# Second routing run in output-order tiles of 128 rows, threaded through the sixteen chunks of the attention

**Profile.** The page is one execution under the profiler, slowest core; times in us unless marked ns, Lnnn a source line. Parts: engine busy times, 40 slices in busy tenths (PEclk is TensorE's granted clock), DMA queues, the critical chain, the costliest instruction groups (busy, mean ns, idle before and its releaser), DMA issues.

```text
span 825.9 us, 18791 instructions
## 1 busy us (share of the span) xinstructions
PE 624.2 (76%) x4430; PEld 532.9 (65%) x4431; DVE 460.5 (56%) x1652; ACT 440.0 (53%) x1585; POOL 387.1 (47%) x529
## 2 busy tenths in 40 slices
PE   3788850039999999346899984999967760899993
PEld 2567650039999999323445544999966760899993
DVE  4478753017777777599803453343446754355552
ACT  2456641028999999224633334577734440566662
POOL 4047777738888888666300000000003774366663
PEclk9755555559999999768999995899985555899998
DMA  6701112113333332344200116222121223333330
GB/s 238 219 31 54 52 57 77 54 52 94 94 90 90 90 90 81 115 156 134 68 22 19 49 51 214 75 74 68 49 102 46 100 103 123 105 107 106 98 97 9
DMA packets 64387, 73.38 MB, mean 89 GB/s; under 512 B 11605, under 2 KB 51289, under 8 KB 64085
## 3 DMA queue, kind: packets, MB, share of 16 engines
q1 hardware_dynamic: 53636, 49.53, 20.0%
q0 software_dynamic: 10704, 23.33, 8.3%
HBM read 40.14 MB, written 33.13 MB: 89 GB/s over the span
## 4 chain that ended last, share of the span: by engine, by line
PE 56%; POOL 14%; DVE 10%; issue 9%; ACT 4%; DMA 3%; SPq 1%; DVEq 0%; POOLq 0%; ACTq 0%
PE ps L1005 16%; POOL expert_slots L555 11%; PE ps L1021 10%; PE ps L1163 7%; PE ps L1145 4%; PE ps L933 2%; PE ps L1092 2%; PE ps L997 2%; PE ps L905 2%; PE ps L947 2%; DVE stat L1191 2%; PE ps L1094 1%; ACT catB L650 1%; PE ps L1126 1%; DVE X L1485 1%
## 5 line engine op out<-in xcount | busy, mean ns | idle before, releaser
L1005 PE MATMUL ps<-xT,uT 128*128 128x128 f32 x1288 | 174.1, 279 | 0.4
L1005 PEld LDWEIGHTS ps<-xT,uT 128*128 128x128 f32 x1288 | 159.6, 195 | 2.9 <-issue 2.6
L555 POOL DMA_INDIRECT expert_slots<-catB,pos x42 | 40.8, 972 | 230.9 <-DVE pos L1349 219.7
L581 POOL DMA_INDIRECT expert_results<-O,dest x105 | 109.3, 1041 | 29.8 <-issue 25.2
L997 PE MATMUL ps<-ident,XB 128*128 128x128 f32 x161 | 44.9, 279 | 70.0 <-DMA XB<-expert_slots 70.0
L1424 DVE SCALAR_TENSOR_TENSOR hid<-ps,uT,gate 128x128 f32<-128x128 f32 x210 | 63.9, 346 | 49.7 <-ACT gate L749 48.7
L555 POOL DMA_INDIRECT expert_slots<-travel,pos x63 | 60.9, 966 | 55.5 <-DVE pos L1349 36.9
L732 ACT ACTIVATE xT<-ps 128x128 f32<-128x128 f32 x161 | 45.5, 283 | 74.7 <-PE ps L997 63.6
L875 ACT ACTIVATE gram_dn<-ps 128x128 f32<-128x128 f32 x256 | 66.3, 323 | 35.4 <-PE ps L1149 35.4
L755 ACT ACTIVATE hid<-ps,uT 128x128 f32<-128x128 f32 x224 | 63.9, 368 | 33.6 <-PE ps L1005 33.6
L585 POOL DMA_INDIRECT out<-O,dest x56 | 56.1, 1001 | 42.2 <-POOL dest L566 25.5
(11 more groups left out here) (250 smaller groups left out, 1282.0 us busy)
## 6 DMA issues: line engine op xcount, KB each, us to landing
XB<-expert_slots SPq DMA_DIRECT2D x56, 130.0 KB
XB<-expert_slots SPq DMA_DIRECT2D x105, 66.0 KB
travel<-expert_results SPq DMA_DIRECT2D x14, 448.0 KB, 4.1
travel<-attention_x SPq DMA_DIRECT2D x32, 98.0 KB
travel<-attention_xf SPq DMA_DIRECT2D x32, 98.0 KB
gu_y<-in_wtab SPq DMA_DIRECT2D x1, 3088.0 KB, 16.7
X<-in_x SPq DMA_DIRECT2D x1, 2688.0 KB, 9.2
gu_y<-in_wtab SPq DMA_DIRECT2D x1, 2064.0 KB, 9.6
```

What stands on the lines that cost most here:

```text
L555: po.indirect_dma_start(out=slots[r], out_offset=bass.IndirectOffsetOnAxis(ap=pos[t][:, k, n:n + 1], axis=0), in_=TG[r][t][k][:, n, :], in ...
L581: po.indirect_dma_start(out=results, out_offset=bass.IndirectOffsetOnAxis(ap=dest[u][:, 0:1], axis=0), in_=O[u % OUT_SLOTS][:, :], in_offs ...
L1005: ins = mm(ps[2 + u % 4][:, c * BLK:(c + 1) * BLK], WB[u % W_SLOTS][:, c * P:(c + 1) * P], xT[u % 2][:, :], start=True, stop=True)
```

**Starting point.**

| what | value |
|---|---|
| time, median of 3 runs | 827.96 us (826.14 to 828.88) |
| the profiled execution's own time / its span | 827.63 us / 825.9 us |
| mean granted TensorE clock over the span | 0.824 of full |
| busy over the span: PE / DVE / ACT / POOL | 76% / 56% / 53% / 47% |
| first relu of a gram matrix starts (ACT L875) | 508.5 us |
| relu with its column sum (ACT L875, x256): activate / read accumulator, mean | 323 ns / 256 ns |
| VectorE scaling of both maps, 784 columns (L1559, x16), mean | 1521 ns |
| GpSimd multiply of 896 columns, contiguous (L621), mean | 1682 ns |
| GpSimd indirect DMA of one tile (L555, from catB), mean | 972 ns |
| first / last indirect DMA of the second routing run starts | 629.7 / 693.7 us |

**Task.**

```python
# x: [128 images, 128 channels, 7, 7] float32; 128*49 = 6272 tokens of 128 channels
x = x + class_conv(_ln_c(x))
t = tokens(x); t = t + experts_top2(_ln_t(t)); x = images(t)      # 8 experts, first routing run
f = _ln_c(x)
xf  = cbr(concat(four dilated branches of f))                     # feature map, [128, 128, 49]
a1, a2 = _attn(xf), _attn(f)       # per image: normalise, relu(a a^T) [128x128], divide by column sums
x = x + cbr(f + a1 @ xf + a2 @ xf, w6)                            # 1x1 convolution w6, relu
t = tokens(x)
n = _ln_t(t)
p = softmax(n @ Ws + bs)                                          # second routing run
t = t + experts_top1(n, argmax(p)) * max(p)                       # 8 experts, width 512
```

**Change tried.** The second routing run no longer follows the attention but is threaded through it, chunk by chunk. The attention's sum goes into Z (the memory of X) in image order, so 128 neighbouring columns of Z are 128 consecutive output rows; 8 images give 392 of them, which is 3 tiles. Two chunks make a batch of 6 tiles (the last has 7), 8 batches in all. The residual is stored to DRAM ahead of it (the new transfers of tokens_d) and loaded back by batch. VectorE scales the first map's features alone and GpSimd the second map's; GpSimd then sends up to three or four tiles a step. PSUM banks 5, 6 and 7 go to the routing, so the products of all chunks share bank 4. The rows of the routing live in four homes outside catB, three of 6 tiles and one of 7. The loops over chunks are unrolled.

```diff
+BATCHES = CHUNKS // 2
+HALF_TILES = 3
@@ SyncE
+                sp.wait_ge(c_add, g + 1)
+                sp.dma_start(group(tokens_d, g), group(X, g)).then_inc(s_saved, 16)
...
+            sp.wait_ge(s_saved, 16 * GROUPS)
+            for k in range(ROW_SLOTS):
+                load_residual(k)
+            for c in range(2, CHUNKS):
+                load_att(c)
+                if c % 2 == 0 and c // 2 - 1 >= ROW_SLOTS:
+                    load_residual(c // 2 - 1)
+            load_residual(BATCHES - 1)
             sp.wait_ge(a_app, CHUNKS)
             sp.dma_start(dn_1, wdown1).then_inc(s_wts3, 16)
@@ GpSimd
-            send(1)
+            for c in range(STEPS + 1):
+                if c < CHUNKS:
+                    scale_second(c)
+                for h, lag in ((0, 5), (1, 6)):
+                    k = batch_at(c, lag)
+                    if k is not None:
+                        send_half(k, h)
@@ ScalarE
-            over_chunks(act, relu_step)
-            route(1)
+            def step(c):
+                new, ready, turned_k, chosen = (batch_at(c, lag) for lag in (2, 3, 4, 5))
+                if c < CHUNKS:
+                    relu_bank(c, 0)
+                if chosen is not None:
+                    exponents(chosen)
+                if turned_k is not None:
+                    turned_tokens(turned_k, 1)
+                if c < CHUNKS:
+                    relu_bank(c, 1)
+                if ready is not None:
+                    normalise_tokens(ready)
+                if c < CHUNKS:
+                    relu_bank(c, 2)
+                    relu_bank(c, 3)
+                if ready is not None:
+                    turned_tokens(ready, 0)
+                if new is not None:
+                    deviations_of(new)
@@ TensorE
-            grams(0, 0, 1)
-            grams(1, 1, 1)
-            apply(0, 0)
-            with pe.Fori(1, CHUNKS // 2) as i:
-                grams(2 * i, 0, i + 1)
-                apply(2 * i - 1, 1)
-                grams(2 * i + 1, 1, i + 1)
-                apply(2 * i, 0)
-            apply(CHUNKS - 1, 1)
-            pe.wait_ge(a_z, CHUNKS)
-            route(1)
+            def apply(c):
+                u = c % 2
+                wait_from(pe, a_z, c)
+                pe.wait_ge(a_xs, c + 1)
+                pe.wait_ge(a_xs1, c + 1)
...
+            def conv_tiles(c):
+                pe.wait_ge(a_z, c + 1)
+                wait_from(pe, s1["add"], c)
+                for i, tile in enumerate(half_tiles(c // 2, c % 2)):
+                    ins = mm(ps[5][:, i * P:(i + 1) * P], Z[:, tile * P:(tile + 1) * P], perm[:, :], start=True, stop=True)
+                ins.then_inc(s1["conv"], 1)
...
+            def step(c):
+                ready, turned_k, chosen = (batch_at(c, lag) for lag in (3, 4, 5))
+                if 1 <= c <= CHUNKS:
+                    apply(c - 1)
+                if turned_k is not None:
+                    logits_of(turned_k)
+                if chosen is not None:
+                    rank_tiles(1, chosen, len(batch_tiles(chosen)))
+                if 1 <= c <= CHUNKS:
+                    conv_tiles(c - 1)
+                if c + 1 < CHUNKS:
+                    gram_pair(c + 1, 0)
+                if ready is not None:
+                    turn_tokens(ready, 0)
+                if c + 1 < CHUNKS:
+                    gram_pair(c + 1, 1)
+                if ready is not None:
+                    turn_tokens(ready, 1)
@@ VectorE
-            route(1, [0])
+            def step(c):
+                new, turned_k, chosen = (batch_at(c, lag) for lag in (2, 4, 5))
+                if 1 <= c <= CHUNKS:
+                    add_products(c - 1)
+                if chosen is not None:
+                    place_best(choice, 1, chosen, batch_tiles(chosen))
+                if 1 <= c <= CHUNKS:
+                    add_residual(c - 1)
+                if c < CHUNKS:
+                    scale_features(c, c % 2)
+                elif turned_k is not None:
+                    choose(turned_k)
+                if new is not None:
+                    scale_tokens(new)
+                if c < CHUNKS and turned_k is not None:
+                    choose(turned_k)
```

More of the change, by code:

```diff
@@ L112, in build @@
         tokens_out = out.rearrange("b (n c) -> (b n) c", c=C)
+        tokens_d = dram("tokens", (B, NPIX * C))
         a1_d = dram("attention_xf", (NPIX, B, C))
@@ L177, in build @@
                    .rearrange("p (n c) -> p n c", c=RW) for i in range(4)]
[L179 to L182, removed]
+        TG0 = [at_travel[0:2], at_travel[2:4], at_gram[0:2], at_gram[2:4]]
         YK = [[travel[:, (2 * u + k) * GW:(2 * u + k + 1) * GW] for k in range(2)] for u in range(2)]
@@ L226, in build @@
         tab_r = sb("tab_r", [1, MAXB], I32)
-        XB = [sb(f"XB{u}", [P, RW1]) for u in range(UNR)]
+        XB_cols = sb("XB", [P, UNR * RW1])
+        XB = [XB_cols[:, u * RW1:(u + 1) * RW1] for u in range(UNR)]
+        row_homes = (pads_cols[:, 0:2 * HALF_TILES * RW1], XB_cols[:, 0:2 * HALF_TILES * RW1],
+                     travel[:, 4 * ATT_W:4 * ATT_W + 2 * HALF_TILES * RW1], HT_A2[:, :])
+        TG1 = [home.rearrange("p (n c) -> p n c", c=RW1) for home in row_homes]
+        Z = X[:, :]
         xT = [sb(f"xT{u}", [P, BLK]) for u in range(2)]
@@ L287, in build @@
         s_scat = [sem(f"rows_sent{t}") for t in range(ROW_SLOTS)]
+        s_saved = sem("tokens_saved")
+        s_resid = [sem(f"residual_loaded{t}") for t in range(ROW_SLOTS)]
         s_y = [sem(f"y_loaded{u}") for u in range(2)]
@@ L337, in sent, with half_tiles, batch_tiles, batch_at @@
             slot = g % ROW_SLOTS
-            before = sum(TOPK[r0] * len(range(slot, GROUPS, ROW_SLOTS)) for r0 in range(r))
-            return 16 * ROW * (before + TOPK[r] * (g // ROW_SLOTS + 1))
+            groups = len(range(slot, GROUPS, ROW_SLOTS)) if r == 1 else g // ROW_SLOTS + 1
+            own = sum(len(batch_tiles(k)) for k in range(slot, g + 1, ROW_SLOTS)) if r == 1 else 0
+            return 16 * (ROW * TOPK[0] * groups + own)
+        def half_tiles(k, h):
+            first = HALF_TILES * (2 * k + h)
+            return range(first, NPIX if (k, h) == (BATCHES - 1, 1) else first + HALF_TILES)
+        def batch_tiles(k):
+            return range(half_tiles(k, 0).start, half_tiles(k, 1).stop)
         def there(g):
             return not isinstance(g, int) or g < GROUPS
[L345 to L351, removed]
+        def batch_at(step, lag):
+            return (step - lag) // 2 if step >= lag and (step - lag) % 2 == 0 and (step - lag) // 2 < BATCHES else None
+        STEPS = 2 * (BATCHES - 1) + 6
         def over_blocks(eng, r, body):
@@ L416, in experts_load @@
                     sp.dma_start(slots[r][ds(n + e * REGION, BLK), :], rows).then_inc(R[r]["pads"], 16)
-                for g in range(GROUPS - ROW_SLOTS, GROUPS):
+                last = (GROUPS, BATCHES)[r]
+                for g in range(last - ROW_SLOTS, last):
                     sp.wait_ge(s_scat[g % ROW_SLOTS], sent(r, g))
@@ L470, in load_kind, with load_att, load_residual @@
                     sp.dma_start(att[u][k][rows, :, :], images).then_inc(a_ld[u], 16)
-            def load_att(c, u):
+            def load_att(c):
                 sp.wait_ge(a_gram, 4 * (c - 1))
                 for k in range(2):
-                    load_kind(c, u, k)
+                    load_kind(c, c % 2, k)
+            def load_residual(k):
+                if k >= ROW_SLOTS:
+                    sp.wait_ge(s_scat[k % ROW_SLOTS], sent(1, k - ROW_SLOTS))
+                tiles = batch_tiles(k)
+                rows = tokens_d.rearrange("b (n c) -> (b n) c", c=C)[tiles.start * P:tiles.stop * P, :]
+                sp.dma_start(TG1[k % ROW_SLOTS][:, 0:len(tiles), AT_X:RW1],
+                             rows.rearrange("(t p) c -> p t c", p=P)).then_inc(s_resid[k % ROW_SLOTS], 16)
             for g in range(GROUPS):
@@ L644, in evacuate_pair, with scale_shift, route_first @@
                 ins.then_inc(sem_done, 1)
-            def scale_shift(w, src, dst):
+            def scale_shift(w, src, dst, tiles=ROW):
                 act.sem_inc(tick, 1)
-                for n in range(ROW):
+                for n in range(tiles):
                     ins = act.activation(dst(n), src(n), ACT.Identity, scale=rs[w][:, n:n + 1], bias=shift[w][:, n:n + 1])
                 return ins
-            def route(r):
-                s = R[r]
+            def route_first():
+                s = R[0]
                 def deviation_a(g):
@@ L700, in turned_b @@
                     evacuate_pair(H[:, :, :].rearrange("p n c -> p (n c)"), (4, 5), s["tt"])
[L702 to L706, removed]
+                for g in range(2):
+                    deviation_a(g)
+                    normalise_a(g, g)
+                    turned_a(g)
                 deviation_b(0)
@@ L882, in _, with relu_bank @@
             act.preload_act_table_set("natural_log_exp_and_others")
```

(152 more changed lines are left out.)

324 lines of the change are left out of this document (134 added, 190 removed).

**Outcome.** The edit cost 2.0% of the run time.

| what | before | after |
|---|---|---|
| time, median | 828.42 us (826.14 to 829.19, 4 runs) | 844.29 us (842.70 to 847.37, 4 runs) |
| ratio of the times, 95% interval | | 1.0201 [1.0165, 1.0236] |
| the profiled execution's own time / its span | 827.63 / 825.9 us | 847.37 / 845.6 us |
| first relu of a gram matrix starts | 508.5 us | 508.2 us |
| last product of the attention ends | 607.95 us | 682.76 us |

The kernel became 2.0% slower. The stages ahead of the attention and the experts are where they were. The time moved in two places: the routing's remainder after the attention shrank from 97.8 to 41.4 us, so 56 us were hidden, and the attention that hides it grew from 99.5 to 174.6 us, so 75 us were paid. The profiled execution after is the longest of its four, 3 us above their median, so the traces differ by 20 us where the medians differ by 16.

What follows compares the result with a forecast made beforehand. TensorE was taken to bound the attention, nothing the routing after it. 508.5 + 7 + 16 x 8.9 = 658 us, then 38 us unhidden: experts begin at 696 in place of 705.8, 10 us won, 817 us; range 800 to 838.

Steps and rivals of the forecast that it cites:

- The attention was bound by TensorE: Attention before the change: TensorE busy 23.95 of 24 us at full clock, 5.8 us a chunk after some 7 us of start.
- the stages ahead of it and the experts don't change: Outside the attention and routing: times stay; the experts only begin earlier, at 696 us in place of 705.8.
- The new stores of the tokens: Added transfers of the tokens to DRAM: claimed to fall where the DMA engines have room.
- TensorE's own work grows to 7.9 us a chunk: Attention chunks: three routing tiles and some ranks add 2.1 us a chunk to TensorE's 5.8 us.
- ScalarE, VectorE and GpSimd stay below TensorE in busy time: Each chunk: ScalarE 4.2 plus about 2 us, VectorE about 5, GpSimd three sends of 0.97 and a scaling of about 0.8.
- TensorE is open for 0.6 to 1 us a chunk where the convolution waits for the sum, so 8.9 us a chunk: Attention chunks: the convolution's wait for VectorE's sum lengthens 7.9 to 8.9 us, so the attention ends at 658 us.
- GpSimd scales in 0.8 us, half of its 896-column multiply: Second map's scaling in each chunk: about 0.8 us on GpSimd, taken as half of the 1682 ns multiply.
- What can't be hidden: Last batch of seven tiles after the attention: 37 us, with the sum before it 38, then the experts begin.
- The strongest way to the other side: Attention chunks: TensorE's new waits pull its clock below full, 10.5 us a chunk, 26 us later, 843 us; slower given 0.23.

**Why the prediction was wrong.**

Forecast were 817 us, 800 to 838, with 0.70 for faster; measured were 844.29 us against 828.42, a ratio of 1.0201 [1.0165, 1.0236]. The direction was wrong.

**The main cause** is the order of VectorE's program. In each step of a chunk it adds the residual and takes the statistics of the last chunk, which wait for product, sum and convolution, ahead of scaling the features of the next chunk, whose data had been ready for 5.0 us in every second chunk (0.4 to 2.2 us in the others). That closes a loop through TensorE, VectorE and GpSimd of 9.7 to 10.0 us at full clock. On top of it the clock is lower where the loop leaves gaps on TensorE (mean 0.94 from 558 to 640 us, and 1.00 once the gaps were filled with matmuls that nobody reads): 10.7 us a chunk in the mean, where it was 5.8. With the scaling put ahead of the residual, and nothing else altered, the kernel took 825.48 us, 19 us less, and TensorE's waiting for the scaled features fell from 24.4 to 4.6 us. That is still no gain over the kernel before (0.9977 [0.9948, 1.0006]).

Step by step:

- *The attention was bound by TensorE, and the stages ahead of it and the experts don't change.* Right: the first relu starts at 508.2 us (508.5 before), and the experts take 121.4 us (120.1). The new stores of the tokens cost nothing that is seen.
- *TensorE's own work grows to 7.9 us a chunk.* Right: where nothing else stands in the way (every second chunk with VectorE's order mended) a chunk takes 7.8 us. One reading beside it was slightly off and changes nothing: ScalarE has 4.1 us a chunk from the attention (16.93 of 24 us), not 4.2.
- *ScalarE, VectorE and GpSimd stay below TensorE in busy time, and TensorE is open for 0.6 to 1 us a chunk where the convolution waits for the sum, so 8.9 us a chunk.* **This is the step that failed.** The busy times were about right, but they were added up engine by engine. None of the engines is full; what counts is the chain through them, and I followed it only from the product over the sum to the convolution (0.8 us of waiting when nothing covers it), not on to the residual, the scaling and the next product. From first to last sum 10.7 us a chunk were measured; counted as the forecast counts (7 us of start, then sixteen chunks) it is 10.5 against 8.9, which puts the last product 25 us later (682.8 against 658 us). With the scaling put ahead of the residual the last product ended at 662.99 us, so 20 of the 25 us are the order's.
- *GpSimd scales in 0.8 us, half of its 896-column multiply, beside VectorE's half.* The work is of that size, but it took 1.53 us. GpSimd's scaling starts 0.05 us after VectorE's (0.82 us) and ends 0.74 to 0.77 us after it in all sixteen chunks, which fits two operations run one after the other; what was overlooked is that the two halves of the scaling meet. So the division gains nothing: with both maps scaled on VectorE alone that took 1.5 us too, and the kernel 848.57 us. The direction doesn't hang on it.
- *What can't be hidden, from the last product to the first expert matmul, is 38 us.* Near: 41.4 us. With the order mended this miss and the last product's 5 us (663 against 658) are what parts 825.48 us from the 817 forecast.
- *The strongest way to the other side: the new waits pull the clock down, 10.5 us a chunk, 843 us.* The numbers are nearly those measured, but the mechanism is only part of it, so that they meet is in part luck. With filler matmuls in the gap the clock rose from 0.94 to 1.00 and the time fell to 838.01 us, still above the kernel before. Of the 10.7 us a chunk in the kernel after, 9.8 are what its chunks at full clock take, and the other 0.9 is by subtraction the lower clock. I had given this side 0.23, as a risk of the clock alone; the loop that stands behind it was to be read from the diff.

The balance: 75 us were paid in the attention for 56 us taken from behind it, and 1 us went in the experts. TensorE's own work makes up 2.0 to 2.1 us a chunk of what was paid, some 33 us. The rest, 42 us, is the loop, the waits in it and the clock; 20 of them went when VectorE's order was mended (the last product ended at 662.99 in place of 682.76 us). When the order was mended on VectorE (19 us) and the normalising of a batch was put behind ScalarE's last relu too (3 us more, 822.11 us), the threaded routing was ahead of the kernel before by 0.8% [0.5%, 1.1%]. How the remaining waits would be taken away wasn't tried.

**What to carry to other kernels.**

When a stage is threaded through another, don't add the busy times: write each engine's new program down for one step and follow what each piece waits for, once round until you are back at the piece you began with; that length bounds the step, however idle the engines are. On an engine that works in order, put what the next round needs ahead of what only finishes the last one. An idle time's releaser (here GpSimd, 24.4 us) names the last link of the loop, not the one to mend; look for the piece whose inputs had been ready long before it started (here 5.0 us in every second chunk). And when an operation is divided between VectorE and GpSimd, look in the trace whether the two halves overlap: here the pair took 1.58 us, and VectorE alone 1.48.

**What the runs showed of the hardware.**

GpSimd's multiply of 392 columns took 1534 ns, 3.9 ns a column, while its multiply of 896 columns in the kernel before took 1682 ns, 1.9 ns a column. The small one never ran alone: VectorE's multiply of the other map, also with both inputs in the on-chip memory (SBUF), starts 0.05 us earlier each time.

```profile
643.45 0.82 DVE L1665 TENSOR_TENSOR gu_y<-catB,ginv 128x392 f32<-128x392 f32 x1
643.50 1.53 POOL L609 TENSOR_TENSOR gu_y<-catB,ginv 128x392 f32<-128x392 f32 x1 [4.67 <-DVE ginv L1662]
```

VectorE's ends at 644.27 us and GpSimd's at 645.03, 0.76 us later, and this distance is 0.74 to 0.77 us in all sixteen chunks. 0.76 us is 1.9 ns a column, the pace of the multiply of 896 columns. So the trace fits GpSimd standing still while VectorE multiplies. No run starts the two apart, and the small multiply also writes with a step and reads an operand broadcast, so that this is the cause is argued and not shown.

The other way round, a small VectorE operation with two inputs from the same memory stands still while GpSimd multiplies. In the kernel after, one of 6 columns takes 0.93 us, from 644.13 us until GpSimd's multiply is over at 645.03; in the kernel with both maps scaled on VectorE the same operation takes 0.16 us:

```profile
644.13 0.93 DVE L1701 TENSOR_TENSOR rnrm<-sd 128x6 f32<-128x6 f32 x1
```

```profile
644.09 0.16 DVE L1699 TENSOR_TENSOR rnrm<-sd 128x6 f32<-128x6 f32 x1
```

The Trainium skill, "SBUF — State Buffer", section "Who interferes with whom", calls the port pair that VectorE and GpSimd share an exclusive lock: whichever starts first has it for the whole instruction, and a VectorE operation with two inputs from SBUF contends for it with a GpSimd operation that reads SBUF; by that rule, the trace agrees, with 0.93 us against 0.16, and with GpSimd's multiply ending 0.76 us after VectorE's.

TensorE's clock fell and rose within the attention of the kernel after. Of its sixteen products eight took 3.78 us, five took 5.41 us, and the first, third and last took 6.6 to 7.0. Where products of 3.78 us follow each other, from 598 to 618 and from 630 to 655 us, the granted clock is 1.00, the 2.4 GHz level. From 558 to 640 us TensorE was busy for 66.75 of 82 us at a mean clock of 0.94, and it waited 0.9 and 2.1 us in turn ahead of the products. Four of the five products of 5.41 us stood behind a wait of 2.1 us, but so did two of 3.78. Matmuls whose result nobody reads, laid into these waits, went with a clock of 1.00 in the same stretch, and the kernel took 838.01 us in place of 844.29.
